# Two block ends without GpSimd's drain, and three loads issued ahead of the last boundary

### Which function is being tuned?

```
x = x + layernorm(attention(layernorm(x)))
x = x + layernorm(moe(layernorm(x)))

# moe: scores = sigmoid(x @ gate.T); the best 4 of 8 groups, then the best 6 experts
for gate_up, down, c in experts:             # c: the token's weight for this expert, or 0
    acc += c * ((silu(x @ gate_up[:128].T) * (x @ gate_up[128:].T)) @ down.T)
out = acc + shared_experts(x)
```

### Which lines change?

Both the first and the second block are opened with `no_gpsimd_drain=True`, which leaves out the drain of GpSimd's DMA work at the block's end and uses a barrier of semaphores alone. At the end of the second block SyncE waits for the semaphores of GpSimd's last scatters and issues the third block's first three loads, into buffers that lie at the place of `pair_all`, a tensor of the first block. In the third block SyncE begins with the fourth load. The third block keeps its drain.

```diff
-            block = attn.enter_context(nc.Block())
+            block = attn.enter_context(nc.Block(no_gpsimd_drain=True))
...
+        RING, HT, EARLY = 6, TB // 2, 3
+        NH = NT // HT
+        first_y = [nc.alloc_sbuf_tensor_at(f"first_y{k}", [P, HT, CHOICES, D], F32,
+                                           offset=home[pair_all.name] + k * HT * CHOICES * D * 4) for k in range(EARLY)]
+        first_y_loaded = [sem(whole, f"first_y_loaded{k}") for k in range(EARLY)]
...
-            block = moe.enter_context(nc.Block())
+            block = moe.enter_context(nc.Block(no_gpsimd_drain=True))
...
                 sp.dma_start(w_raw[0], expert_w[0]).then_inc(M["w_loaded0"], 16)
+
+                for k in range(GROUP):
+                    sp.wait_ge(M[scattered[k]], 16 * UT * (more + 1))
+                for m in range(EARLY):
+                    sp.dma_start(first_y[m][:], y_rows(m)).then_inc(first_y_loaded[m], 16)
...
-            y_in = [sb(f"y_in{k}", [P, HT, CHOICES, D]) for k in range(RING)]
+            y_in = [*first_y, *[sb(f"y_in{k}", [P, HT, CHOICES, D]) for k in range(EARLY, RING)]]
...
-            y_loaded = [sem(fin, f"s_y_loaded{k}") for k in range(RING)]
+            y_loaded = first_y_loaded + [sem(fin, f"s_y_loaded{k}") for k in range(EARLY, RING)]
...
-                for m in range(NH):
+                for m in range(EARLY, NH):
```

More of the change, by code:

```diff
@@ L1495, in _, with y_rows @@
                         keep_units()
+        RING, HT, EARLY = 6, TB // 2, 3
[3 more added lines that the diff above has]
+        first_y_loaded = [sem(whole, f"first_y_loaded{k}") for k in range(EARLY)]
+        def y_rows(m):
+            return y_dram[m * (HT * P * CHOICES):(m + 1) * (HT * P * CHOICES), :].rearrange(
+                "(t p k) d -> p t k d", p=P, k=CHOICES)
         with ExitStack() as moe:
@@ L1774, in gau_moe_sandwich @@
             sb = lambda name, shape, dtype=F32: tensor(fin, name, shape, dtype)
-            RING, HT = 6, TB // 2
-            NH = NT // HT
-            y_in = [sb(f"y_in{k}", [P, HT, CHOICES, D]) for k in range(RING)]
+            y_in = [*first_y, *[sb(f"y_in{k}", [P, HT, CHOICES, D]) for k in range(EARLY, RING)]]
             total = [sb(f"total{k}", [P, HT, D]) for k in range(3)]
@@ L1783, in gau_moe_sandwich @@
                 out_ready out_stored pe_summed pe_taken""".split()}
-            y_loaded = [sem(fin, f"s_y_loaded{k}") for k in range(RING)]
+            y_loaded = first_y_loaded + [sem(fin, f"s_y_loaded{k}") for k in range(EARLY, RING)]
+            assert nc.sbuf_base <= home[pair_all.name]
             block = fin.enter_context(nc.Block())
             PE_ROWS = CHOICES - 2
-            def y_rows(m):
-                return y_dram[m * (HT * P * CHOICES):(m + 1) * (HT * P * CHOICES), :].rearrange(
-                    "(t p k) d -> p t k d", p=P, k=CHOICES)
             def tiles(m):
```

### What does the profiler show before the change?

How to read it: one execution, slowest core, us unless ns; L and a number is a source line. 1 busy time by engine, 2 the same in 40 slices (tenths; PEclk the granted TensorE clock), 3 DMA queues, 4 the chain that set the end, 5 groups by cost and what they waited for, 6 DMA issues and landing times. The chain is left out here.

```text
span 1186.4 us, 21724 instructions
## 1 busy us (share of the span) xinstructions
PE 1088.7 (92%) x5802; PEld 916.2 (77%) x5802; DVE 763.4 (64%) x2030; ACT 761.5 (64%) x1502; POOL 552.7 (47%) x660
## 2 busy tenths in 40 slices
PE   3999999998999999999989889599999999998586
PEld 3778888877887788888778778499999999997232
DVE  4962344655559743655455666378888888887387
ACT  3766646554657666475546466389999899998022
POOL 3300010453336006363523576457777777777254
PEclk9999999999999999999999999899999999999798
DMA  5457001022224494031322532499999899995797
GB/s 175 142 184 242 36 1 41 32 113 84 74 77 162 175 311 175 34 139 66 119 80 75 209 136 101 143 326 318 319 327 323 302 319 324 320 324 204 310 418 277
DMA packets 79616, 223.58 MB, mean 188 GB/s; under 512 B 13730, under 2 KB 35618, under 8 KB 76962
## 3 DMA queue, kind: packets, MB, share of 16 engines
q1 hardware_dynamic: 53042, 146.11, 36.5%
q0 software_dynamic: 20736, 62.94, 13.4%
q10 hardware_dynamic: 5776, 13.76, 3.1%
HBM read 143.08 MB, written 96.89 MB: 202 GB/s over the span
## 5 line engine op out<-in xcount | busy, mean ns | idle before, releaser
L1599 POOL DMA_INDIRECT y_scratch<-y_out,y_index x240 | 237.9, 991 | 103.0 <-ACT y_out L1701 53.8
L1168 DVE TENSOR_TENSOR s_pairs<-s_f,s_pairs 128x512 fp32r<-128x512 f32 x128 | 88.6, 692 | 218.3 <-ACT s_pairs L854 216.8
L25 PE MATMUL bank<-s_pairs,v_hi 128*128 128x512 f32 x512 | 206.3, 403 | 15.5 <-DVE s_pairs L1168 8.8
L470 POOL DMA_INDIRECT rows_scratch<-token_rows,row_index x168 | 171.0, 1018 | 87.2 <-issue 44.3
L27 PE MATMUL bank<-s_pairs,v_lo 128*128 128x512 f32 x512 | 202.4, 395 | 0.0
L26 PE MATMUL bank<-s_pairs,v_hi 128*128 128x512 f32 x512 | 201.3, 393 | 0.0
L848 ACT ACTIVATE s_f<-bank,last_bias 128x512 f32<-128x512 f32 x120 | 82.5, 688 | 181.0 <-PE bank L27 180.9
L25 PEld LDWEIGHTS bank<-s_pairs,v_hi 128*128 128x128 f32 x512 | 97.0, 190 | 41.4 <-issue 15.3
L25 PE MATMUL bank<-uT_hi,w_up_hi 128*128 128x384 f32 x320 | 115.6, 361 | 4.1 <-DVE w_up_lo L1741 3.4
L27 PEld LDWEIGHTS bank<-s_pairs,v_lo 128*128 128x128 f32 x512 | 96.9, 189 | 22.2
L26 PEld LDWEIGHTS bank<-s_pairs,v_hi 128*128 128x128 f32 x512 | 97.1, 190 | 19.8
(11 more groups left out here) (295 smaller groups left out, 2706.4 us busy)
## 6 DMA issues: line engine op xcount, KB each, us to landing
y_in<-y_scratch SPq DMA_DIRECT2D x16, 1536.0 KB, 20.1
first_rows<-rows_scratch SPq DMA_DIRECT2D x41, 480.0 KB
x_rows<-rows_scratch SPq DMA_DIRECT2D x40, 480.0 KB
first_w<-in_expert_w SPq DMA_DIRECT2D x41, 384.0 KB
rows_scratch<-in_fill_rows SPq DMA_DIRECT2D x32, 480.0 KB, 11.4
w_raw<-in_expert_w SPq DMA_DIRECT2D x40, 384.0 KB
u_scratch<-u_blk ACTq DMA_DIRECT2D x8, 1024.0 KB, 4.4
u_blk<-u_scratch SPq DMA_DIRECT2D x8, 1024.0 KB, 4.9
```

Source lines behind the costliest of these rows:

```text
L25: pe.matmul(out, w[0], x[0], start=first, stop=False)
L470: pool.indirect_dma_start(rows_dram, bass.IndirectOffsetOnAxis(ap=row_index[slot(B)][:, t, c:c + 1], axis=0), token_rows[slot(B)][:, t, :] ...
L1168: dve.tensor_tensor(s_lo[j % 2], s_f32[:, j % 2, :], s_hi[j % 2].bitcast(F32), ALU.subtract).then_inc(Z["s_lo_ready"], 1)
L1599: pool.indirect_dma_start(y_dram, bass.IndirectOffsetOnAxis(ap=y_index[k][:, t:t + 1], axis=0), y_out[k][:, t, :], None).then_inc(M[scatte ...
```

### What were the times without the change?

| what | value |
|---|---|
| median of 3 runs | 1184.8 us |
| the profiled execution's own time | 1188.21 us |
| its span in the profile | 1186.4 us |
| busy share of PE / DVE / ACT / POOL | 92% / 64% / 64% / 47% |
| HBM read and written over the span | 202 GB/s |
| mean granted TensorE clock | 0.979 of full speed |

### Faster or slower?

New time over old: 0.9945, so faster.

The changed kernel took 1178.5 us (median of 8 runs, 1175.68 to 1181.79), and the kernel before, run on the same chip, 1185.28 us (median of 8): a ratio of 0.9945, 95% interval 0.9931 to 0.9958. That is 6.75 us less, with an interval of 5.0 to 8.2 us.

What follows compares the result with a forecast made beforehand. The prediction took the stage after the first boundary as bound by TensorE and that after the second by the transfers. Its sum was 1184.8 - 1.8 - 2.7 = 1180.3 us, range 1177.6 to 1183.2.

Steps and rivals of the forecast that it cites:

- Both gaps lie on the path that sets the end: Both block boundaries: TensorE stands still there, so shortening either gap should move everything behind it forward.
- The first gap gives 1.8 us: First boundary: without the drain, engines enter early, convert weights and wait for rows; 1.8 us gained of 6.8 us.
- The second gap gives 2.7 us: Second boundary: SyncE issues loads shortly after the last scatter's traffic ends, 3.2 us before the old first load; 2.7 us gained.
- The allowance of 0.5 us for SyncE's wait: Second boundary: 0.5 us left for SyncE waiting on the scatters' semaphores, within the 3.2 us between traffic's end and first load.
- Three loads keep the DMA engines fed over the barrier: Second boundary: three 1.5 MB loads at 363 GB/s take about 13 us, longer than the barrier.
- The strongest way to the other side: Both boundaries: block exit waits for SyncE's transfers, first gain lost, some 4 us idle, about 1187 us; slower given 0.05.

### Why was the prediction right, and where a term was too small?

The forecast was 1180.3 us, with a range of 1177.6 to 1183.2; the changed kernel took 1178.5. The main cause of the measured 6.75 us is that both gaps at the block ends became shorter. In the two traces, the gap from the last copies of the attention block on ScalarE to TensorE's first turn of the expert block fell from 8.15 to 5.33 us, and the gap from the last scatter to the first sum of the last stage from 12.00 to 9.14 us: 5.7 us together, inside the measured interval of 5.0 to 8.2 us. Taken apart, the first block's drain alone taken out saved 3.3 us (1181.03 us), and at the second boundary the drain alone taken out saved 2.8 us (1182.34 us) and the early loads alone, with both drains kept, 2.0 us (1181.96 us).

- **Both gaps lie on the path that sets the end.** This held. Behind each gap the stages were not longer: the last stage took 75.4 to 76.1 us in all seven traces, and the expert stage 328.0 to 330.7 us with no tie to the change.
- **The first gap gives 1.8 us.** This was the term of the sum that was too small: the trace has 2.8 us. The mechanism was right in that the engines enter early and then wait for the rows. But 1.8 us was counted from the end of all of SyncE's transfers to ScalarE's start. TensorE's first turn waits for the first of the two row loads alone, which landed 4.22 us after it went out; the transfers as a whole went on until about 762.3 us, 0.7 us after the turn had begun. After the change the turn begins 4.35 us after the loads go out (757.25 to 761.60), where it was 7.14 us before (760.93 to 768.07). In the busy tenths of the DMA engines after the change, from 757 to 764 us, the transfers end with the thirtieth slice of 0.175 us:

```profile
DMA  9993808948799999999998999996300000968445
```

- **The second gap gives 2.7 us.** The trace has 2.9 us from the last scatter to the first load (5.41 to 2.48) and 2.86 us to the first sum (12.00 to 9.14). The allowance of 0.5 us for SyncE's wait was too large: the load went out 0.08 us after the scatter had landed. The Trainium skill, DMA: Bandwidth & Descriptors, section "Two DMAs through the same engine are not ordered", says that the order between two DMAs comes from waiting on the first one's completion semaphore before the second is issued. What the change does at this place is that wait, and the trace shows it: the waits of SyncE's queue on this line end with a scatter's landing (us in total, times, longest).

```profile
SPq L1605 <- DMA y_scratch<-y_out,y_index: 24.6, 2, 20.8
```

- **Three loads keep the DMA engines fed over the barrier.** This held. The fourth load went out 2.19 us after the first with the second drain out, and 3.28 us after it with that drain in, before any of the three had landed; the first sum came 9.1 to 9.4 us after the last scatter in both cases.
- **The strongest way to the other side, that leaving a block waits for SyncE's own transfers.** It rested on one coincidence, that ScalarE's start followed the end of the transfers by 1.8 us. It fell twice. With the loads early and both drains kept, the fourth load went out while the first three were in flight. With both drains kept and the first loads moved behind the first boundary, so that no transfer of SyncE's was in flight there, ScalarE still started 9.8 us after the last scatter, against 9.96 us in the kernel before.
- **The second boundary's gain, from two parts.** The prediction gave that gap one sum and didn't ask which part earns it. Either is enough: the gap was 9.15 us with the second drain alone taken out, 9.20 us with the early loads alone, and 9.14 us with the whole change. With the first drain out and the loads early, but the second drain kept, the kernel took 1178.75 us, the time of the whole change (1178.53 us).

The sum of the prediction was 4.5 us. The gaps' 5.7 us explain 1.2 us of the difference to 6.75 us, most of it the first gap; the remaining 1 us is within the measurement's uncertainty and has no cause shown here. One result stays open: with the first drain put back into the changed kernel, the trace shows 2.9 us saved at the second boundary, but the timed saving was 1.3 us, with an interval that reaches from a loss of 0.4 to a saving of 2.8 us.

### What carries over to other kernels?

Where a block's end stands between one stage's scatters and the next stage's loads, the wait that is needed is that for the scatters' semaphores. At the second boundary here, the drain behind that wait was time in which the DMA engines stood idle (4.25 us between scatters and loads, 1.2 us after the change), and either leaving it out or putting three loads ahead of it won that back; the two together gave nothing more. Loads ahead of a drain are enough only where they outlast it. At the first boundary the weight and row loads already went out ahead of the drain, and leaving the drain out still shortened the gap by 2.8 us: the new block had begun 6.9 us after the row loads went out, while the first rows, in the changed kernel, landed after 4.2 us. When two spans differ by more than the change can reach, cut both traces at the same events: here half of the 11.8 us between the profiled executions lay in stages that the change doesn't touch.

### What did the runs show that was not expected?

The exits through the two drains are not equally long. From the last scatter's landing (taken as 2.4 us after its start) to the first instruction of the next block, the second took 3.0 us in the kernel before (1101.16 to 1104.17), and 3.4 and 3.1 us in the two kernels with three loads in flight. The first took 7.6 us before (760.2 to 767.79), and 7.4 us with the DMA engines idle. Part of this is ScalarE's own work: before, its last copies end at 761.01. But from their end to its next instruction it still took 6.8 us before and 6.7 us with the DMA engines idle, against 1.2 us with the drain out. What makes the first exit longer wasn't found; the transfers in flight are ruled out.

Issuing the first load 0.42 us earlier brought nothing once the drain was out. The first sum came 6.25 us after the first load without early loads (1100.15 to 1106.40) and 6.66 us after it with them (1092.07 to 1098.73), so the two kernels reach it 9.15 and 9.14 us after the last scatter. What takes the difference isn't shown.
